# A layer norm's last step moved from GpSimd to VectorE in an attention kernel

### Which function is being tuned?

```python
def reference(x, adj, a_rel, t_rel, time_w):
    e_struct = jnp.einsum('bid,bjd,rd->bijr', x, x, a_rel)
    tenc = jnp.cos(adj[..., None] * time_w)
    e = jax.nn.leaky_relu(e_struct + jnp.einsum('bijt,rt->bijr', tenc, t_rel), negative_slope=0.2)
    idx = jnp.clip(adj - 1, 0, 4)[..., None]
    sel = jnp.take_along_axis(e, idx, axis=-1)[..., 0]
    alpha = jax.nn.softmax(jnp.where((adj >= 1) & (adj <= 5), sel, -9e15), axis=-1)
    return _layernorm(x + jnp.einsum('bij,bjd->bid', alpha, x), axis=-1)   # eps 1e-5, no scale or shift
```

### Which lines change?

The norm of all batches but the last is applied by VectorE, at the end of its steps 5 and 6, four tiles each. For the last batch GpSimd forms the mean's shift and, by its power operation, the reciprocal root, in the same two parts, and VectorE applies all eight tiles after its last sum, as (y + shift) * rstd. ScalarE and GpSimd apply nothing more. All of the diff:

```diff
--- before.py
+++ after.py
@@ -84,11 +84,9 @@
 BITS_SLOTS = 4
 MASK_SLOTS = 2
 
-APPLIED = [(), (), (), (), (), (0, 1, 2), (3, 4, 5), (6, 7)]
+APPLIED = [(), (), (), (), (), (0, 1, 2, 3), (4, 5, 6, 7), ()]
 
 LAST_PARTS = [(0, 6), (6, 8)]
-POOL_APPLIES = [(4, 5), (6,)]
-ACT_APPLIES = [(0, 1, 2, 3), (7,)]
 PAIR = 16
 
 
@@ -159,7 +157,6 @@
         newton = sb("newton", [P, TILES])
         bounded = sb("bounded", [P, 2 * TILES + 1])
         out_of_bounds = sb("out_of_bounds", [P, 2 * TILES + 1])
-        newton_last = sb("newton_last", [P, TILES])
         suspect = sb("suspect", [P, 2])
         flag = sb("flag", [1, 1], I32)
         g_low = sb("g_low", [P, 1])
@@ -242,12 +239,13 @@
         y_ready = sem("y_ready")
         squared_ready = sem("squared_ready")
         check_step = sem("check_step")
-        last_step = sem("last_step")
+        last_mean_ready = sem("last_mean_ready")
+        last_var_ready = sem("last_var_ready")
         norm_step = sem("norm_step")
         norm_ready = sem("norm_ready")
         last_norm_ready = sem("last_norm_ready")
         applied = sem("applied")
-        applied_by_act = sem("applied_by_act")
+        last_applied = sem("last_applied")
         suspect_step = sem("suspect_step")
         suspect_ready = sem("suspect_ready")
         suspects_summed = sem("suspects_summed")
@@ -398,8 +396,7 @@
             steps(sp, step, -PREP, ALL)
 
             for k, (first, last) in enumerate(LAST_PARTS):
-                sp.wait_ge(applied, ALL - TILES + sum(len(tiles) for tiles in POOL_APPLIES[:k + 1]))
-                sp.wait_ge(applied_by_act, sum(len(tiles) for tiles in ACT_APPLIES[:k + 1]))
+                sp.wait_ge(last_applied, last)
                 sp.dma_start(out_blocks[:, ALL - TILES + first:ALL - TILES + last, :], y[:, 1, first:last, :]).then_inc(out_stored[1], 16)
             for stored, stores in zip(out_stored, STORES):
                 sp.wait_ge(stored, 16 * stores)
@@ -431,15 +428,6 @@
                 until(pool, x_hi_ready, g + 1, loop, PAIR)
                 pool.tensor_tensor(x_lo[:, half, c, 0:D], x_rows[:, g % PAIR, :], x_hi[:, half, c, 0:D].bitcast(F32),
                                    ALU.subtract).then_inc(x_lo_ready, 1)
-
-            def apply_norm(g, loop, part=0):
-                half, c = g // TILES % 2, g % TILES
-                if loop is None and g >= ALL - TILES:
-                    pool.wait_ge(last_norm_ready, 1 + part)
-                else:
-                    until_all(pool, loop, (norm_ready, g // TILES + 1, 2))
-                pool.tensor_scalar(y[:, half, c, :], y[:, half, c, :], rstd[:, half, c:c + 1], shift[:, half, c:c + 1],
-                                   ALU.mult, ALU.add).then_inc(applied, 1)
 
             def normaliser(n, loop):
                 half = n % 2
@@ -451,6 +439,16 @@
                 pool.tensor_tensor(shift[:, half, :], row_sums[:, half * TILES:(half + 1) * TILES], rstd[:, half, :], ALU.mult).then_inc(norm_step, 1)
                 until_all(pool, loop, (norm_step, 3 * n + 3, 6))
                 pool.tensor_scalar(shift[:, half, :], shift[:, half, :], -1.0 / D, None, ALU.mult).then_inc(norm_ready, 1)
+
+            def normaliser_of_last(part):
+
+                first, last = LAST_PARTS[part]
+                pool.wait_ge(y_ready, ALL - TILES + last)
+                pool.tensor_scalar(shift[:, 1, first:last], row_sums[:, TILES + first:TILES + last], -1.0 / D, None, ALU.mult).then_inc(last_mean_ready, 1)
+                pool.wait_ge(squared_ready, ALL - TILES + last)
+                pool.tensor_scalar(squared[:, 1, first:last], squared[:, 1, first:last], 1.0 / D ** 3, EPS, ALU.mult, ALU.add).then_inc(last_var_ready, 1)
+                pool.wait_ge(last_var_ready, part + 1)
+                pool.tensor_tensor(rstd[:, 1, first:last], squared[:, 1, first:last], minus_half[:, first:last], ALU.pow).then_inc(last_norm_ready, 1)
 
             def check_batch(n, loop):
 
@@ -478,18 +476,10 @@
                     normaliser(q // TILES - 1, loop)
                 if q % TILES == 4 and q // TILES < B and present(q - TILES, loop):
                     check_batch(q // TILES - 1, loop)
-                for c in APPLIED[q % TILES]:
-                    g = q - q % TILES - TILES + c
-                    if present(g, loop):
-                        apply_norm(g, loop)
 
             steps(pool, step, -PREP, ALL)
-            step(ALL, None)
-            for c in POOL_APPLIES[0]:
-                apply_norm(ALL - TILES + c, None)
-            step(ALL + 1, None)
-            for c in POOL_APPLIES[1]:
-                apply_norm(ALL - TILES + c, None, part=1)
+            for part in range(len(LAST_PARTS)):
+                normaliser_of_last(part)
             check_batch(B - 1, None)
 
         @block.scalar
@@ -545,12 +535,6 @@
                     act.activation(blocks_of_row(half, row, column, count),
                                    ps_scores[:, score_bank(n), 0:count * P].rearrange("p (c i) -> p c i", i=P), ACT.Relu,
                                    bias=steep_c[:, 0:1], scale=STEEP).then_inc(steep_ready, 1)
-
-            def apply_last(part):
-                act.wait_ge(last_norm_ready, 1 + part)
-                for c in ACT_APPLIES[part]:
-                    act.activation(y[:, 1, c, :], y[:, 1, c, :], ACT.Identity, bias=shift[:, 1, c:c + 1],
-                                   scale=rstd[:, 1, c:c + 1]).then_inc(applied_by_act, 1)
 
             def step(q, loop):
                 if q == -PREP + 1:
@@ -598,8 +582,6 @@
             step(ALL, None)
             step(ALL + 1, None)
             step(ALL + 2, None)
-            apply_last(0)
-            apply_last(1)
             act.wait_ge(flag_ready, 1)
             with act.If(act.value_load(flag[0:1, 0:1]) != 0):
                 general()
@@ -699,16 +681,18 @@
                                          in1=x_rows[:, q % PAIR, :], op0=ALU.mult, op1=ALU.add,
                                          accum_out=row_sums[:, q % PAIR:q % PAIR + 1]).then_inc(y_ready, 1)
 
-            def normaliser_of_last(part):
+            def apply_norm(g, loop):
+                half, c = g // TILES % 2, g % TILES
+                until_all(dve, loop, (norm_ready, g // TILES + 1, 2))
+                dve.tensor_scalar(y[:, half, c, :], y[:, half, c, :], rstd[:, half, c:c + 1], shift[:, half, c:c + 1],
+                                  ALU.mult, ALU.add).then_inc(applied, 1)
+
+            def apply_last(part):
                 first, last = LAST_PARTS[part]
-                sums, var = row_sums[:, TILES + first:TILES + last], squared[:, 1, first:last]
-                result = rstd[:, 1, first:last]
-                dve.wait_ge(squared_ready, ALL - TILES + last)
-                for k in range(NEWTON_OPS):
-                    newton_rsqrt(dve, k, result, var, newton_last[:, first:last]).then_inc(last_step, 1)
-                    dve.wait_ge(last_step, part * NEWTON_OPS + (k + 1))
-                dve.scalar_tensor_tensor(out=shift[:, 1, first:last], in0=sums, scalar=-1.0 / D, in1=result,
-                                         op0=ALU.mult, op1=ALU.mult).then_inc(last_norm_ready, 1)
+                dve.wait_ge(last_mean_ready, part + 1)
+                dve.wait_ge(last_norm_ready, part + 1)
+                for c in range(first, last):
+                    dve.tensor_scalar(y[:, 1, c, :], y[:, 1, c, :], shift[:, 1, c:c + 1], rstd[:, 1, c:c + 1], ALU.add, ALU.mult).then_inc(last_applied, 1)
 
             def step(q, loop):
                 if present(q - 2, loop):
@@ -733,6 +717,10 @@
                     lower_pT(q, loop)
                 if present(q + 2, loop):
                     mask_scores(q + 2, loop)
+                for c in APPLIED[q % TILES]:
+                    g = q - q % TILES - TILES + c
+                    if present(g, loop):
+                        apply_norm(g, loop)
                 if first_rows:
                     leaky_scores(q - 1 + SCORES, loop)
 
@@ -795,10 +783,9 @@
             dve.wait_ge(factors_loaded, 16 * DC)
             steps(dve, step, -PREP, ALL)
             step(ALL, None)
-            normaliser_of_last(0)
             step(ALL + 1, None)
-            step(ALL + 2, None)
-            normaliser_of_last(1)
+            apply_last(0)
+            apply_last(1)
             find_suspects()
             dve.wait_ge(suspects_summed, 1)
             dve.tensor_copy(flag[:], ps_x[0:1, 0, 0, 0:1]).then_inc(flag_ready, 1)
```

### Where does the old version spend its time?

How to read it: one execution, slowest core, us unless ns; L and a number is a source line. 1 busy time by engine, 2 the same in 40 slices (tenths; PEclk the granted TensorE clock), 3 DMA queues, 4 the chain that set the end, 5 groups by cost and what they waited for, 6 DMA issues and landing times.

```text
span 717.4 us, 18443 instructions
## 1 busy us (share of the span) xinstructions
PE 694.1 (97%) x5416; PEld 665.7 (93%) x5416; DVE 561.7 (78%) x1297; ACT 528.8 (74%) x1018; POOL 566.9 (79%) x702
## 2 busy tenths in 40 slices
PE   7799999999999999999999999999999999999795
PEld 6699999999999999999999999999999999999694
DVE  4697888778697887878778797887878788786664
ACT  5677787777777776877778778777868778776664
POOL 2656579697896979879797997979979697987971
PEclk9999999999999999999999999999999999999998
DMA  4985557669575685956668585686857659485622
GB/s 132 273 264 173 177 170 194 200 194 236 171 211 195 167 254 157 246 176 179 214 179 231 175 228 182 172 237 169 258 158 197 213 156 263 142 225 142 166 59 89
DMA packets 149729, 136.77 MB, mean 191 GB/s; under 512 B 84160, under 2 KB 133312, under 8 KB 149696
## 3 DMA queue, kind: packets, MB, share of 16 engines
q1 hardware_dynamic: 147968, 136.35, 66.2%
q10 hardware_dynamic: 1728, 0.01, 0.1%
HBM read 100.67 MB, written 16.78 MB: 164 GB/s over the span
## 4 chain that ended last, share of the span: by engine, by line
PE 91%; POOL 3%; DMA 2%; DVE 1%; issue 1%; ACT 0%; ACTq 0%; SPq 0%; POOLq 0%; DVEq 0%
PE ps_o L867 50%; PE ps_scores L845 27%; PE ps_sT L830 7%; PE ps_x L855 4%; PE ps_sT L831 3%; POOL y L441 1%; POOL bits L424 1%; DMA maskT<-bits 1%; DMA x_rows<-in_x_dram 1%; DMA a_cols<-in_L_gnn_a_rel_dram 0%; DVE ax_lo L666 0%; DVE xT_lo L663 0%; POOL x_hi L430 0%; POOL x_lo L432 0%; PE ps_o L875 0%
## 5 line engine op out<-in xcount | busy, mean ns | idle before, releaser
L867 PE MATMUL ps_o<-x_hi,pT_hi 128*128 128x258 f32 x1024 | 299.3, 292 | 5.1 <-POOL x_lo L432 5.1
L867 PE MATMUL ps_o<-x_hi,pT_lo 128*128 128x258 f32 x1024 | 290.5, 284 | 0.0
L867 PE MATMUL ps_o<-x_lo,pT_hi 128*128 128x258 f32 x1024 | 289.5, 283 | 0.0
L545 ACT ACTIVATE leaky<-ps_scores,steep_c 128x256 f32<-128x256 f32 (+2 forms) x192 | 111.7, 584 | 157.8 <-PE ps_scores L845 156.6
L424 POOL TENSOR_SCALAR bits<-adj_rows 128x1024 bf16<-128x1024 int32 x128 | 141.7, 1107 | 91.5 <-PE ps_sT L831 65.1
L867 PEld LDWEIGHTS ps_o<-x_hi,pT_hi 128*128 128x128 f32 x1024 | 194.5, 190 | 6.7 <-POOL x_lo L432 5.4
L867 PEld LDWEIGHTS ps_o<-x_lo,pT_hi 128*128 128x128 f32 x1024 | 195.0, 190 | 0.6
L867 PEld LDWEIGHTS ps_o<-x_hi,pT_lo 128*128 128x128 f32 x1024 | 194.1, 190 | 0.0
L657 DVE TENSOR_TENSOR pT_lo<-probs,pT_hi 128x1024 fp32r<-128x1024 f32 x128 | 174.8, 1366 | 18.2 <-ACT pT_hi L510 10.1
L510 ACT ACTIVATE pT_hi<-probs 128x1024 fp32r<-128x1024 f32 x128 | 134.6, 1052 | 11.2 <-PE ps_o L867 11.2
L845 PE MATMUL ps_scores<-xT_hi,ax_hi 128*128 128x384 f32 (+2 forms) x384 | 132.1, 344 | 7.4 <-DVE ax_lo L666 6.8
(11 more groups left out here) (84 smaller groups left out, 938.4 us busy)
## 6 DMA issues: line engine op xcount, KB each, us to landing
adj_rows<-in_adj_dram SPq DMA_DIRECT2D x128, 512.0 KB, 4.4
x_prep<-in_x_dram SPq DMA_DIRECT2D x64, 256.0 KB, 2.9
x_rows<-in_x_dram SPq DMA_DIRECT2D x64, 256.0 KB, 3.0
out_dram<-y SPq DMA_DIRECT2D x30, 512.0 KB, 3.3
maskT<-bits SPq DMA_TRANSPOSE x128, 3.1
out_dram<-y SPq DMA_DIRECT2D x1, 768.0 KB, 3.7
out_dram<-y SPq DMA_DIRECT2D x1, 256.0 KB, 3.4
a_cols<-in_L_gnn_a_rel_dram ACTq DMA_DIRECT2D x2, 2.5 KB, 2.9
```

What stands on the lines that cost most here:

```text
L545: act.activation(blocks_of_row(half, row, column, count), ps_scores[:, score_bank(n), 0:count * P].rearrange("p (c i) -> p c i", i=P), ACT ...
L867: last = pe.matmul(ps_o[:, q % 2, 0:DS], left[:, q % 2, a, :], right[:, half, a, :], start=(a == 0 and m == 0), stop=(a == TILES - 1 and m ...
```

### How fast was the old version?

| | before |
|---|---|
| time, median of 3 runs | 722.49 us (721.73 to 722.66) |
| the profiled execution's own time | 719.49 us |
| its span | 717.4 us |
| granted TensorE clock, mean | 0.995 |
| busy: TensorE matmul | 694.1 us (97%) |
| busy: VectorE | 561.7 us (78%) |
| busy: ScalarE | 528.8 us (74%) |
| busy: GpSimd | 566.9 us (79%) |
| of it, applying the norm (L441) | 120.9 us, 123 operations, mean 991 ns |
| longest single wait of TensorE for GpSimd (x_lo L432) | 5.1 us, once |

### What happened to the run time?

The edit cost 3.3% of the run time.

The changed kernel takes 743.7 us (743.26 to 745.97, 4 runs) against 722.11 us: a ratio of 1.0329, 95% interval 1.0306 to 1.0351. The forecast was 722.0 us, with 720.7 to 724.5 as its range. The profiled execution spans 742.1 us, 24.7 more than before.

A forecast was written before the change was run, and what follows sets the result against it. The prediction took TensorE to bound the body of the kernel. From 722.5 us it added 0.4 us of stall in the loop and took 0.9 us off the end, giving 722.0 us, with a range of 720.7 to 724.5.

The forecast's parts named there:

- TensorE bounds the body, and time taken from GpSimd shortens nothing by itself.: Loop: TensorE is busy 40.00 of 40 us, so taking about 120 us from GpSimd gains nothing by itself.
- Each added operation costs 0.2 to 0.35 us.: VectorE's loop: a plain apply was estimated at 0.2 to 0.35 us, so 0.8 to 1.4 us for four.
- The four of step 5 mostly vanish in a wait of 0.69 us.: End of VectorE's step 5: four added operations meet a 0.69 us wait for TensorE and mostly vanish in it.
- 1.37 us of room before the probabilities, so 0 to 0.1 us of stall a batch.: After step 6: pT_lo ends 1.37 us before TensorE's matmuls; 0 to 0.1 us stall per batch, 15 times, about 0.4 us.
- VectorE's long operations shrink with GpSimd relieved.: Loop: VectorE operations of 1.37 and 1.41 us, where others their size take 1.23, should shrink a little.
- 0.3 to 1.4 us off the end.: End: the bounds check no longer stands behind a GpSimd apply; 0.3 to 1.4 us gained, 0.9 in the middle.
- The strongest way to a slower kernel: Loop: operations nearer 0.4 us, or GpSimd slowed; pT_lo 0.2 us late in 15 batches, 3 us lost, 724.6 us.

The follow-up runs named there:

- the new end alone: The kernel before with only the change's new end, the loop's norm still applied by GpSimd in three steps: 719.17 us, ratio 0.9991 against the kernel before.

### Why was the prediction wrong?

The kernel took 743.7 us and not 722.0. The main cause: VectorE's plain tensor_scalar on SBUF tiles (the apply, which scales and shifts one tile of y) is held up while a GpSimd operation runs, and the loop's applies stand just where GpSimd works. An apply that met a GpSimd operation took 0.80 us in the mean, one that met none 0.40; four in a row took 2.6 to 3.0 us where undisturbed ones take 1.4. That alone made a batch 44.3 us in place of 42.8. With GpSimd paused during the applies, the batches without a jump back took 43.15 us; with GpSimd free but the apply in a form that wasn't held up (it sums as well, and left the shift out), and the loop body shortened, they took 42.9 and the kernel 714.6 us, against 736.9 with the plain form and the same loop body. GpSimd hardly suffered from the applies: beside one, its x_hi (the high part of x) took 0.44 us and not 0.40, its bits of the adjacency 1.09 and not 1.04. The second cause: VectorE's loop body grew from 289 to 323 records of the trace and was fetched again in each iteration, with a stall of 3.6 to 3.8 us at each jump back; it cost 1.5 us of the kernel at each of the five jumps. With the body shortened alone the kernel fell from 743.7 to 736.9 us, and useless waits that lengthened it again brought 744.4. With GpSimd paused and the body short it took 724.4.

The Trainium skill, "SBUF — State Buffer", section "Who interferes with whom", says that such a tensor_scalar can run in a mode that takes the port pair shared with GpSimd for the whole instruction, while the form that also writes an accumulator doesn't. The runs agree: 730 ns in the mean for the one, 464 to 479 ns for every one of the other, though the second also read one scalar fewer. The Trainium skill, "Runtime: NRT & Kernel Launch", section "Instruction fetch mechanics", says that a taken branch whose target lies outside the loaded window waits for a fetch. The runs agree as to the wait. There, blocks of 16 KiB are named; here VectorE's queue had 27 further entries that moved 0.22 MB, 8 KB each and some microseconds apart, and the measurement decides.

Point by point:

- "TensorE bounds the body, and time taken from GpSimd shortens nothing by itself." Right for the full batches. Wrong for the last one, whose steps lack the scores of a later batch: TensorE had waited 5.1 us there for GpSimd's x_lo, a row that the table of the profile before showed. In the changed kernel that wait was 1.7 us, but one of 2.5 us for VectorE's pT_lo had come beside it, and the last batch went only from 35.5 to 34.5 us; with the form that wasn't held up it took 30.8.
- "Each added operation costs 0.2 to 0.35 us." This is the step that failed: the term was mis-sized most. With GpSimd paused, one starts 0.33 us after another, inside the estimate; in the loop of the changed kernel the step between them was 0.68 us in the mean in step 5 and 0.71 in step 6. I took the price from an operation that reads PSUM, and left out what GpSimd does to one that doesn't. The warning was in the profile before: GpSimd's own apply took 552 ns at the least and 991 in the mean, and the 30 of them that ran beside VectorE's pT_lo (the low part of the probabilities) and mask took 1.55 us in the mean. Where one engine's operations suffer beside another's, the reverse can happen too, for other operations.
- "The four of step 5 mostly vanish in a wait of 0.69 us." In the stretch looked at they took 2.58 us, so about 1.9 us went on into step 6, on top of step 6's own 3.0.
- "1.37 us of room before the probabilities, so 0 to 0.1 us of stall a batch." With applies that weren't held up, four in 1.67 us, batches took 42.9 us in place of 42.8, so this step held for them. At 3.0 us it did not, and I looked at one consumer. The wait that came first was another: the scores' matmuls of step 7 need ax_lo, the low part of x diag(a), made at the start of VectorE's step 7. There the room was 1.9 us (its end at 416.25, the matmul at 418.14), and TensorE waited for it 13 times more than before, some 0.8 us each.
- "VectorE's long operations shrink with GpSimd relieved." pT_lo fell from 1366 to 1313 ns, while the mask's mean rose from 861 to 938. As a sum it came to nothing.
- "0.3 to 1.4 us off the end." Right in the trace, 0.7 us, and too little to show in a time: with the new end alone the ratio was 0.9991 (0.9975 to 1.0006).
- The strongest way to a slower kernel was named right in kind, late probabilities in every batch from operations at 0.4 us or a GpSimd slowed beside them, and sized at 3 us where the loss of the loop's batches was about 20. It had the direction of the quarrel wrong: VectorE was the one slowed. The code's length, 7.5 us in all, was not thought of.

What stays open: which of the 1.5 us of a batch belongs to each of the two groups of applies; whether the sum or the missing second scalar kept the other form from being held up; why batches still took 43.15 us with GpSimd paused; and where between 307 and 323 records the length starts to matter. A kernel with the whole norm, shift included, in such a form was not tried.

### What carries over to other kernels?

Before work is moved from GpSimd to VectorE, look for the pair's contention in the rows: compare the least and the mean time of one shape on each engine, and lay the new operation beside what the other engine runs at that moment. Price it in the form in which it will stand, not from a neighbour that reads PSUM. When a body of a loop grows on an engine that is nearly critical, look at the instruction queue's entries and at the first operation after the jump, and work out the room for every consumer of the late engine, not for one.

### What did the runs show of the hardware?

- A plain fp32 tensor_scalar on 128x256 takes 0.40 us on VectorE alone (0.33 us from one to the next) and up to 1.13 us beside a GpSimd operation; the form that also sums, with one scalar from a tile, takes 0.47 us, 0.40 from one to the next, beside GpSimd or not. It is 0.07 us slower than the plain form undisturbed.
- GpSimd's x_hi (128x256) took 0.40 us beside VectorE's short operations, 0.44 beside a plain apply and 1.33 in the mean beside VectorE's pT_lo and mask, which read two SBUF tiles each.
- A loop body of 307 trace records on VectorE was not fetched again, one of 323 was, with a stall of 3.6 to 3.8 us at each jump; bodies of 327 and 337 records stalled 3.9 to 4.8 and 2.8 to 3.3 us.
- A stall of 2.8 to 3.3 us costs nothing that shows in the kernel before (720.69 against 719.61 us, ratio 1.0002); one of 3.6 to 3.8 us costs about 1.5 us a jump in the changed kernel, and one of 4.1 to 4.5 us costs 1.9 with GpSimd paused.
- A stall for instructions can be printed as a wait for another engine: 2.09 us were put down to TensorE, while padded kernels with the same stall showed 1.75 and 2.29 us of "issue".
